# Eight products of expert weights, computed in the experts block or in the program's opening block

**Profiler page.** The page is one execution under the profiler, slowest core; times in us unless marked ns, Lnnn a source line. Parts: engine busy times, 40 slices in busy tenths (PEclk is TensorE's granted clock), DMA queues, the critical chain, the costliest instruction groups (busy, mean ns, idle before and its releaser), DMA issues. The chain is left out here.

```text
span 2133.9 us, 47985 instructions
## 1 busy us (share of the span) xinstructions
PE 1775.2 (83%) x17794; PEld 1342.2 (63%) x17794; DVE 1174.5 (55%) x3134; ACT 1052.3 (49%) x1738; POOL 334.6 (16%) x344
## 2 busy tenths in 40 slices
PE   5878588882599779999999995999978888890499
PEld 2678476661477567777777774677654677670276
DVE  5323499984577614444444443777754555557633
ACT  4522466651588514444544442777746555550243
POOL 0000122220255400000000001011100333333011
PEclk9999799995799959999999996999999899995699
DMA  2399766543111200000000000000002111111001
GB/s 89 85 239 244 194 164 177 159 116 128 44 30 28 73 26 1 1 0 0 0 0 0 0 1 15 1 1 1 1 14 73 58 51 50 49 41 41 16 35 40
DMA packets 114465, 121.97 MB, mean 57 GB/s; under 512 B 15016, under 2 KB 103600, under 8 KB 111280
## 3 DMA queue, kind: packets, MB, share of 16 engines
q1 hardware_dynamic: 114352, 120.42, 20.0%
HBM read 68.47 MB, written 37.75 MB: 50 GB/s over the span
## 5 line engine op out<-in xcount | busy, mean ns | idle before, releaser
L959 DVE SCALAR_TENSOR_TENSOR g_x<-moe_p_y,moe_cw,g_x 128x128 f32 (+1 forms) x512 | 144.2, 345 | 265.6 <-PE moe_p_y L854 256.0
L595 DVE TRANSPOSE_TENSOR_REDUCE core_top<-core_p_s 128x32 bf16<-128x1024 f32 x192 | 239.7, 1248 | 79.0 <-PE core_p_s L717 76.6
L854 PEld LDWEIGHTS moe_p_y<-moe_w,moe_act_t 128*128 128x128 f32 x2048 | 247.5, 192 | 54.1 <-issue 53.7
L912 ACT ACTIVATE moe_act_t<-moe_p_h,moe_b 128x512 f32<-128x512 f32 x256 | 174.3, 687 | 208.5 <-PE moe_p_h L846 205.3
L642 ACT ACTIVATE core_prob<-core_p_s 128x1024 f32<-128x1024 f32 x192 | 196.8, 1025 | 160.6 <-PE core_p_s L687 158.2
L734 PE MATMUL core_p_o<-core_vb,core_prob 128*64 128x36 f32 x6144 | 221.1, 229 | 61.7 <-DVE core_on L628 60.6
L548 POOL TENSOR_TENSOR core_spread<-core_top,g_delta 128x512 bf16<-128x512 bf16 x192 | 200.2, 1043 | 430.2 <-DVE core_top L608 382.4
L734 PEld LDWEIGHTS core_p_o<-core_vb,core_prob 128*64 128x64 f32 x6144 | 200.7, 140 | 89.4 <-issue 63.7
L717 PEld LDWEIGHTS core_p_s<-core_qm,core_kst 64*128 64x128 f32 x3072 | 191.6, 192 | 94.4 <-issue 67.0
L717 PE MATMUL core_p_s<-core_qm,core_kst 64*128 64x128 f32 x3072 | 228.3, 290 | 26.3 <-ACT core_qm L660 26.3
L854 PE MATMUL moe_p_y<-moe_w,moe_act_t 128*128 128x128 f32 x2048 | 249.2, 275 | 0.0
(11 more groups left out here) (184 smaller groups left out, 2519.3 us busy)
## 6 DMA issues: line engine op xcount, KB each, us to landing
bias_scratch<-bias_keep SPq DMA_DIRECT2D x64, 512.0 KB, 7.4
core_bt<-bias_scratch SPq DMA_DIRECT2D x32, 1024.0 KB, 6.0
core_vb<-attn_v SPq DMA_DIRECT2D x384, 36.0 KB, 1.9
core_mt<-in_mask SPq DMA_DIRECT2D x64, 128.0 KB
g_x<-in_x SPq DMA_DIRECT2D x8, 512.0 KB, 7.0
attn_kt<-in_ctx_t SPq DMA_DIRECT2D x4, 1024.0 KB, 7.9
proj_ctx<-in_ctx_t SPq DMA_DIRECT2D x64, 64.0 KB
proj_ctx<-in_ctx_t SPq DMA_DIRECT2D x16, 256.0 KB, 2.6
```

Of the source, the lines that this page charges most:

```text
L595: v.tensor_reduce(top[:, par, :], p_s[:, slot, :, :].rearrange("p g (n c) -> p (g n) c", c=32), AX.X, ALU.max, apply_transpose=True).then_ ...
L854: last = mm(p_y[:, e % 2, u, :], act_t[:, e % 2, hb, u * D:(u + 1) * D], w3[:, e, hb, :], start=(hb == 0), stop=(hb == 1))
L912: nc.scalar.activation(act_t[:, e % 2, hb, :], p_h[:, e % 2, hb, :], ACT.Silu, bias=b12[:, 2 * e + hb:2 * e + hb + 1]).then_inc(s_a, 1)
L959: last = v.scalar_tensor_tensor(xt_, p_y[:, e % 2, u, :], cw[:, par, u, e:e + 1], xt_, ALU.mult, ALU.add)
```

**Starting point.**

| | us |
|---|---|
| median of 3 timed runs | 2147.39 |
| lowest, highest of them | 2143.17, 2152.14 |
| the profiled execution's own time | 2135.67 |
| its span in the trace | 2133.9 |
| TensorE busy in the span | 1775.2 (83%) |
| VectorE busy | 1174.5 (55%) |
| ScalarE busy | 1052.3 (49%) |
| GpSimd busy | 334.6 (16%) |

**Computes.**

```python
def _L0_ffn_ref(x, Wr, br, W1, b1, W2, b2, W3, b3):
    logits = jnp.einsum('bsd,de->bse', x, Wr) + br
    ...
    for e in range(n_experts):
        h = jnp.einsum('bsd,dh->bsh', x, W1[e]) + b1[e]
        h = jnp.einsum('bsh,hk->bsk', h, W2[e]) + b2[e]
        a = jax.nn.silu(h)
        y = jnp.einsum('bsh,hd->bsd', a, W3[e]) + b3[e]
        out = out + cw[..., e:e + 1] * y
```

**Patch.** The products move from `experts_block` to the opening block, now called `start_block`, which also does the first normalisation's arithmetic (its formulas go into a helper, `moments`, and the first `norm_block` call disappears). SyncE loads the biases and then w1t and w2 in four pairs of experts, behind x on the same queue; TensorE computes w12 and b12, ScalarE copies w12 out, VectorE adds b2 into a b12 that lives for the whole program. There are four accumulators for w12 in place of two. SyncE stores w12 to a DRAM scratch tensor in four pieces, and waits at the end of the block for all four to have landed. The `norm_block` ahead of the experts gets two loads, w12 from the scratch tensor and w3; `experts_block` loads only b3, wr and br, and its TensorE waits for these three and for the two earlier loads.

```diff
-def load_block(nc, g, io):
+def start_block(nc, g, io):
...
+                sp.dma_start(b1c[:], io["moe_b1"]).then_inc(s_bias, 16)
+                sp.dma_start(b2c[:], io["moe_b2"]).then_inc(s_bias, 16)
+                for n in range(EXPERTS // 2):
+                    two = slice(2 * n, 2 * n + 2)
+                    sp.dma_start(w1t[:, two, :, :], io["moe_w1t"][:, two, :, :]).then_inc(s_w[n], 16)
+                    sp.dma_start(w2[:, two, :, :], io["moe_w2"][:, two, :, :]).then_inc(s_w[n], 16)
                 for q in range(pieces):
                     sp.wait_ge(s_x[q], 16)
-                sp.wait_ge(s_const, 16)
+                for n in range(EXPERTS // 2):
+                    two = slice(2 * n, 2 * n + 2)
+                    sp.wait_ge(s_w12k, 2 * n + 2)
+                    sp.dma_start(g.w12_dram[:, two, :], w12[:, two, :]).then_inc(g.s_spilt, 16)
+                sp.wait_ge(g.s_spilt, 8 * EXPERTS)
+
+            @block.tensor
+            def _(pe):
+                mm = nc.tensor.matmul
+                pe.wait_ge(s_bias, 32)
+                for e in range(EXPERTS):
+                    pe.wait_ge(s_w[e // 2], 32)
+                    need(pe, s_w12k, e - 3)
+                    for hb in range(2):
+                        last = mm(p_w[:, e % 4, 0:HID], w1t[:, e, hb, :], w2[:, e, hb, :],
+                                  start=(hb == 0), stop=(hb == 1))
+                    last.then_inc(s_w12, 1)
+                    for kb in range(2):
+                        for hb in range(2):
+                            last = mm(p_b[:, 2 * e + kb:2 * e + kb + 1],
+                                      w2[:, e, hb, kb * D:(kb + 1) * D], b1c[:, e, hb:hb + 1],
+                                      start=(hb == 0), stop=(hb == 1))
+                last.then_inc(s_b12, 1)
+
+            @block.scalar
+            def _(act):
+                act.wait_ge(s_var, 1)
+                nc.scalar.activation(half[:], var[:], ACT.Sqrt).then_inc(s_root, 1)
+                for e in range(EXPERTS):
+                    act.wait_ge(s_w12, e + 1)
+                    nc.scalar.copy(w12[:, e, :], p_w[:, e % 4, 0:HID]).then_inc(s_w12k, 1)
...
+                dve.wait_ge(s_stat, TILES)
+                moments(v, dve, g, half, sq, var, s_v, s_var)
                 dve.wait_ge(s_const, 16)
...
+                dve.wait_ge(s_root, 1)
+                v.reciprocal(g.rstd[:], half[:]).then_inc(s_v, 1)
+                dve.wait_ge(s_bias, 32)
+                dve.wait_ge(s_b12, 1)
+                v.tensor_tensor(g.b12[:], p_b[:, 0:2 * EXPERTS], b2c[:], ALU.add).then_inc(s_b12k, 1)
...
-def norm_block(nc, g, tag):
+def norm_block(nc, g, tag, loads=()):
...
                 m.clear_old(sp)
+                if loads:
+                    sp.wait_ge(g.s_spilt, 8 * EXPERTS)
+                for to, of in loads:
+                    sp.dma_start(to[:], of).then_inc(g.s_experts, 16)
...
-        names = ("moe_w1t", "moe_w2", "moe_b1", "moe_b2", "moe_w3", "moe_b3", "moe_wr", "moe_br")
+        names = ("moe_b3", "moe_wr", "moe_br")
...
                 pe.wait_ge(s_w, 16 * len(names))
-                for e in range(EXPERTS):
...
-                pe.wait_ge(s_w12k, EXPERTS)
-                pe.wait_ge(s_b12k, 1)
-
+                pe.wait_ge(g.s_experts, 32)
...
-                dve.wait_ge(s_b12, 1)
-                v.tensor_tensor(b12[:], p_l[:, 0:2 * EXPERTS], b2c[:], ALU.add).then_inc(s_b12k, 1)
-
+                dve.wait_ge(s_w, 16 * len(names))
...
-            norm_block(nc, g, "norm0")
...
+                norm_block(nc, g, "norm2", ((g.w12, g.w12_dram), (g.w3, io["moe_w3"])))
+                experts_block(nc, g, io)
```

More of the change, by code:

```diff
@@ L149, in bc, with moments @@
     return ap.to_broadcast(list(shape))
-def load_block(nc, g, io):
+def moments(v, dve, g, half, sq, var, s_v, s_var):
+    even, odd = g.stat[:, :, 1], g.stat[:, :, 4]
+    v.tensor_tensor(g.mean[:], even, odd, ALU.add).then_inc(s_v, 1)
+    v.tensor_tensor(half[:], even, odd, ALU.subtract).then_inc(s_v, 1)
+    v.tensor_tensor(var[:], g.stat[:, :, 2], g.stat[:, :, 5], ALU.add).then_inc(s_v, 1)
+    dve.wait_ge(s_v, 3)
+    v.tensor_scalar(g.mean[:], g.mean[:], 0.5, None, ALU.mult).then_inc(s_v, 1)
+    v.tensor_tensor(sq[:], half[:], half[:], ALU.mult).then_inc(s_v, 1)
+    v.tensor_scalar(var[:], var[:], 1.0 / D, LN_EPS, ALU.mult, ALU.add).then_inc(s_v, 1)
+    dve.wait_ge(s_v, 6)
+    v.scalar_tensor_tensor(var[:], sq[:], 0.25, var[:], ALU.mult, ALU.add).then_inc(s_var, 1)
+def start_block(nc, g, io):
     with ExitStack() as stack:
-        m = Mem(nc, stack, "load", g)
+        m = Mem(nc, stack, "start", g)
         pieces = 8
-        s_const, s_stat = m.sem("constants_in"), m.sem("stats_done")
+        half, sq, var = (m.sb(n, [PARTS, TILES]) for n in ("half", "sq", "var"))
+        w1t = m.sb("w1t", [PARTS, EXPERTS, 2, D])
+        w2 = m.sb("w2", [PARTS, EXPERTS, 2, HID])
+        b1c = m.sb("b1c", [PARTS, EXPERTS, 2])
+        b2c = m.sb("b2c", [PARTS, EXPERTS * 2])
+        w12 = m.sb("w12", [PARTS, EXPERTS, HID])
+        p_w = m.ps("p_w", [PARTS, 4, 512])
+        p_b = m.ps("p_b", [PARTS, 512])
+        s_const, s_stat, s_bias = m.sem("constants_in"), m.sem("stats_done"), m.sem("biases_in")
         s_x = [m.sem(f"x_in{n}") for n in range(pieces)]
+        s_w = [m.sem(f"experts_in{n}") for n in range(EXPERTS // 2)]
+        s_v, s_var, s_root = m.sem("vector_step"), m.sem("variance"), m.sem("root")
+        s_w12, s_w12k, s_b12, s_b12k = (m.sem(n) for n in (
+            "w12_done", "w12_kept", "b12_done", "b12_kept"))
         per = TILES // pieces
@@ L775, in experts_block @@
         m = Mem(nc, stack, "moe", g)
[L776 to L782, removed]
+        w12, b12, w3 = g.w12, g.b12, g.w3
         b3 = m.sb("b3", [EXPERTS, D])
@@ L814, in _ @@
                 m.clear_old(sp)
-                for name, to in zip(names, (w1t, w2, b1c, b2c, w3, b3, wr, br)):
+                for name, to in zip(names, (b3, wr, br)):
                     sp.dma_start(to[:], io[name]).then_inc(s_w, 16)
@@ L1613, in program @@
         if stages > 2:
-            norm_block(nc, g, "norm2")
-            experts_block(nc, g, io)
+            with ExitStack() as experts:
+                e = Mem(nc, experts, "experts")
+                g.w12 = e.sb("w12", [PARTS, EXPERTS, HID])
+                g.w3 = e.sb("w3", [PARTS, EXPERTS, 2, D])
+                g.s_experts = nc.alloc_semaphore("experts_in")
+                norm_block(nc, g, "norm2", ((g.w12, g.w12_dram), (g.w3, io["moe_w3"])))
+                experts_block(nc, g, io)
         if stages > 3:
```

20 lines of the change are left out of this document (9 added, 11 removed).

**Effect.** The kernel now needs 0.64% less time.

The changed kernel took 2131.57 us (median of six runs, 2127.7 to 2134.5) against 2146.54 (2140.5 to 2152.1) for the kernel before: a ratio of 0.9936, interval 0.992 to 0.9952, so 10 to 17 us faster. A second timing on another occasion gave 0.992 (0.9899 to 0.994). The forecast, 2136.7 in a range of 2124 to 2145, held the time; the gain is nearer to 15 than to the 10.7 that the sum gave.

The account below looks back on a forecast made before the run. Blocks closed by all-engine barriers bound the kernel, so time is won only where a block's last engine ends earlier. Experts -35.5 plus opening +24.8 gave -10.7 us: 2136.7 us on the timed median 2147.39, range 2124 to 2145.

Parts of the forecast that it names:

- Experts, -35.5: Experts block: the first normalised tile starts at 744.4 instead of 779.93, -35.5 us, bounds -35.1 and -36.0.
- Opening, +24.8: Opening block: added products and w12 store delay the projection's weights from 20.84 to 45.6, +24.8 us, up to +30.2.
- The clock: Opening block's products: 26.4 us at 1.2 GHz, 3.43 us an expert as before; the term with most doubt.
- The rival: Opening block: the clock rises, gain 11.4 us more, -22.1 in all, 2125.3 us on the median; chance 0.10.
- The sum, -10.7: Whole kernel: experts -35.5 plus opening +24.8 give -10.7 us, 2136.7 us on the median.
- No later block changes by more than 2 us: Later blocks: a sign that the forecast is wrong if any changes its length by more than 2 us.
- Late data: Opening or experts: weight pairs, stores or small loads come late; one gives -5, 2142 to 2147 us; chance 0.13.
- slow projection: Projection: clock stays low, up to 15 chunks cost 3.0 each, +45, in all +34, 2182 us; chance 0.04.

Follow-up runs that it names:

- dense_first: Changed kernel with the opening's 256-column matmuls of all eight experts first, the single-column ones in a loop behind them; 2119.4 us, ratio to before 0.9871.
- warm_up: Changed kernel with ten more 512-column matmuls on TensorE ahead of the opening's products, into an unread accumulator; 2122.8 us, ratio 0.9902.
- warm_both: warm_up with five more 512-column matmuls in the experts block while TensorE waits for the loads there; 2116.1 us, ratio 0.9851.
- after_timed: The changed kernel, unchanged, run once more for its interval and a third trace; traced execution 2125.35 us.

**Why the prediction was right, and where it was off.**

- *Experts, -35.5*: the block shortened by 34.7 in the first trace and 35.2 by the means. The issue at 0.34 us behind the core's last instruction (0.39 measured: 760.49 to 760.88), the landing and the unchanged router chain are as worked out; the first tile came 9.2 us after the core's last statistics, where 8.5 was said, since the last small load landed later.
- *Opening, +24.8*: 26.25, and 26.4 by the means. The first matmul was at 17.8 instead of 16.8 (the first pair of weights came a microsecond later), and the store with its wait 2.94 instead of 2.44. That it is TensorE's list which sticks out, that SyncE's wait for the store closes the block and that ScalarE and VectorE are hidden was as said.
- *The clock*: the row of before was the right price, 3.41 us an expert. The Trainium skill's rule (page "TensorE: Matmul & The Clock Gate", section "Why this matters for your kernels": keep TensorE busy and it goes to the full clock) does not hold for this list begun at the lower level (27.20 us busy of 27.20 in after, every record at the lower rate). It held once larger matmuls stood in a row, in dense_first and warm_up, and not for the single-column ones behind them in dense_first. The rival was thus not wrong about what a higher clock would give: warm_up's opening is 12.9 shorter, where 11.4 was worked out.
- *The sum, -10.7*: -8.8 by the blocks; -13.7 (10.3 to 17.2) by the timing. Each of the two terms is within 1.6 us, so the mechanism is as forecast. That the time moved by more than the sum is not a merit of it: the sum put the later blocks at nothing, and the remainder of some 5 us is not placed. The blocks alone would have given 2137.7, a microsecond above the forecast; that the 2131.57 lies in the range all the same is luck, since the range reached so low for a risen clock and a quicker base.
- *"No later block changes by more than 2 us"*: wrong as a criterion. By its own sign the forecast would be wrong: between the first two traces the bias tables grew by 3.3 us and the first attention shrank by 3.0. But single executions of one kernel differ by 4 us in the last attention and by up to 3 in others. Only the first wait of the bias tables moved with the change, by 0.8 us; this was not foreseen.
- *Late data* and *slow projection*: the first pair was in use at 17.80 while the transfers ran on until 22, and TensorE waited for no later pair. The projection's clock rose as before, from 52.54 to 58.69 in place of 26.31 to 31.82.

**What to carry to other kernels.**

Work moved "beside" a load runs beside it only for as long as the load still has to run when its first data is there: here 27 us were moved behind a wait of 18, and three quarters of the gain came back as a longer opening block. Price a moved list by its own row at its own clock, and look at the clock first: splitting one loop so that the large matmuls stand in a row gave about as much, in place, as the whole move. And before a block's change of 2 us is explained, trace the same kernel twice.

**What the runs showed of the hardware that was not expected.**

- One list of matmuls (two of 256 columns, four of one column, per expert) ran at either clock to its end: a median of 634 ns a record of the larger ones from the lower level (before, after), 379 from the upper one (warm_up). It does not always keep the level at which it begins: in warm_both, behind a stop of 2.14 us, the first expert ran at the upper one and the other seven at the lower. In a row of 64 single-column ones the clock went from 1.00 to 0.50 with TensorE busy all the time (dense_first).
- Behind stops of nearly the same length the clock may fall or stay: at the bias tables it stayed at 1.00 behind 3.19 and 3.20 us and fell behind 3.22 and 3.29.
- The granted clock cannot be trusted ahead of the first change that a trace records, which in after_timed is behind its opening, at 55.95 us. In that opening it reads 1.00 for a stretch in which each record takes as long as at 0.50 in before (window of after_timed, columns as in rows 4):

```profile
17.80:45.00 27.20, 27.20 (x96) 24.33 (x96) 2.11 (x11) 3.24 (x9) 0.00 (x0) 1.00 0.25 96
```
